# Attention block: a turned tile in every second step goes ahead of its scores and maximum, and three PSUM banks rotate

### What is the reference?

```python
def ref(x, norm_g, norm_b, qkv_w, qkv_b, proj_w, proj_b):      # x: (16, 512, 32, 32), s = 1024
    xf = x.reshape(b, c, s)
    xg = xf.reshape(b, 32, c // 32, s)
    mean = xg.mean(axis=(2, 3), keepdims=True)
    var = xg.var(axis=(2, 3), keepdims=True)
    xn = ((xg - mean) * rsqrt(var + 1e-5)).reshape(b, c, s) * norm_g[None, :, None] + norm_b[None, :, None]
    q, k, v = split(einsum('oc,bcs->bos', qkv_w, xn) + qkv_b[None, :, None], 3, axis=1)   # 8 heads of 64 each
    w = softmax(einsum('bhct,bhcs->bhts', q * scale, k * scale), axis=-1)                 # scale * scale = 1/8
    a = einsum('bhts,bhcs->bhct', w, v).reshape(b, c, s)
    return xf + einsum('oc,bcs->bos', proj_w, a) + proj_b[None, :, None]
```

### Which lines change?

The two banks of `turned` and the bank `dense` become three banks in rotation: the dense chunk of a period has the bank that the first turning of the next period begins with. The two steps of a period now differ. The even one keeps its order on every engine. In the odd one TensorE turns the tile first and then makes the scores, ScalarE is in the order of before (high halves, then exponential), and VectorE subtracts the low halves first and then takes the maximum. The inverted sums of the rows are turned by VectorE, in blocks of 32 by 32, instead of TensorE and ScalarE, and are written out by four transfers. The addition of the v bias to each half is left out; the bias is taken through the projection once, at the start, and added with the projection's own. The group sums use a bank of `scores`. Chunk ("k", part 1) now comes before ("q", part 1). The core of the diff:

```diff
         scores = psum("scores", [P, 2, S])
-        turned = psum("turned", [P, 2, HALF])
+        turned = psum("turned", [P, 3, HALF])
         att_acc = psum("att_acc", [P, HALF])
-        dense = psum("dense", [P, HALF])
...
+        def turned_bank(J, bank):
+            return turned[:, (2 * J + bank) % 3, :]
+        def dense_bank(J):
+            return turned[:, (2 * J + 2) % 3, :]
...
-            def turn_rows():
-                nc.tensor.transpose(dense[0:8, 0:P], recip[:, :], ident[:, :]).then_inc(rows_turned, 1)
...
+            def period(b, j, J, first, final):
+                c, chunk = 2 * j + 2, chunk_at(b, j)
+                scored = not (final and j == PERIODS - 1)
+                pe.wait_ge(probs_ready, 2 * J + 1)
+                if scored:
...
+                    score_tile(c)
+                if J == 0:
+                    pe.wait_ge(*drained(-1, BEFORE[-1]))
+                elif chunk_at(b, j - 1):
+                    pe.wait_ge(*drained(b if j else b - 1, chunk_at(b, j - 1)))
+                if J:
+                    pe.wait_ge(pT_lo, 4 * J - 1)
+                turn_tile(J, 0)
+                if J:
+                    pe.wait_ge(pT_lo, 4 * J)
+                if chunk:
+                    dense_chunk(b, chunk, dense_bank(J))
+                elif J >= 4:
+                    begin_half(b, j, J)
+                    attend(J // 4 - 1, 2 * (j % 4), False)
+                if (not final and 2 * j in (MEAN_STEP, VARIANCE_STEP)) or (first and 2 * j == FOLD_STEP):
+                    pe.wait_ge(probs_ready, 2 * J + 3)
+                    if first and 2 * j == FOLD_STEP:
+                        dense_chunk(b, (0, "f", 0, 0), scores[:, 0, 0:HALF])
+                    else:
+                pe.wait_ge(probs_ready, 2 * J + 2)
+                pe.wait_ge(pT_lo, 4 * J + 2)
+                turn_tile(J, 1)
+                if scored:
+                    score_tile(c + 1)
+                if J >= 4:
+                    if chunk:
+                        begin_half(b, j, J)
+                        attend(J // 4 - 1, 2 * (j % 4), False)
+                    attend(J // 4 - 1, 2 * (j % 4) + 1, j % 4 == 3)
...
+            def period(b, j, J, first, final):
+                scored = not (final and j == PERIODS - 1)
+                chunk = chunk_at(b, j)
+                turned_hi(J, 0, 0)
+                turned_hi(J, 0, 1)
+                if scored:
+                    exp_tile(b, 2 * j + 2)
+                if chunk:
+                    drain_dense(b, dense_count(b, *chunk[1:]), chunk, dense_bank(J))
+                if not final:
+                    normal_hi_at(b, 2 * j)
+                turned_hi(J, 1, 0)
+                turned_hi(J, 1, 1)
+                if scored:
+                    exp_tile(b, 2 * j + 3)
+                if not final:
+                    normal_hi_at(b, 2 * j + 1)
...
-            def scale_att(b, half):
-                dve.wait_ge(att_done, HB * b + half + 1)
-                dve.wait_ge(rows_in, 32 * (HB * b + half + 1))
-                if begun(count := HB * b + half):
-                    dve.wait_ge(att_lo, count)
+            def scale_att(half):
+                dve.wait_ge(att_done, half + 1)
+                dve.wait_ge(rows_in, 32 * (half + 1))
+                if begun(half):
+                    dve.wait_ge(att_lo, half)
                 nc.vector.tensor_tensor(att32[:, :], att_acc[:, :], recip_rows[:, :], ALU.mult).then_inc(att_scaled, 1)
-            def bias_att(b, half):
-                pair = half // 2
-                dve.wait_ge(att_scaled, HB * b + half + 1)
-                nc.vector.tensor_scalar(att32[:, :], att32[:, :], qkvb_sb[:, 2 * CT + pair:2 * CT + pair + 1], None,
-                                        ALU.add).then_inc(att_biased, 1)
...
-            def invert_sums(b, half):
-                dve.wait_ge(probs_ready, TB * b + 8 * half + 8)
-                if begun(count := HB * b + half):
-                    dve.wait_ge(rows_turned, count)
-                nc.vector.reciprocal(recip[:, :], row_sum[:, half % 2, :]).then_inc(recip_ready, 1)
...
+            def invert_sums(half):
+                dve.wait_ge(probs_ready, 8 * half + 8)
+                if begun(half):
+                    dve.wait_ge(rows_out, 64 * half)
+                else:
+                    dve.wait_ge(recip_clear, 1)
+                nc.vector.reciprocal(recip[:, 0:8], row_sum[:, half % 2, :]).then_inc(recip_ready, 1)
+                dve.wait_ge(recip_ready, half + 1)
+                nc.vector.transpose(recip_turned[:, :], recip[:, :]).then_inc(recip_blocks, 1)
+            def period(b, j, J, first, final):
+                scored = not (final and j == PERIODS - 1)
+                t = 2 * j
+                if j % 4 == 0 and J >= 8:
+                    scale_att(J // 4 - 2)
+                if scored:
+                    max_tile(b, t + 2)
+                turned_lo(J, 0, 0)
+                turned_lo(J, 0, 1)
+                if j % 4 == 1 and J >= 8:
+                    att_split_hi(J // 4 - 2)
+                chunk = chunk_at(b, j - 1)
+                if chunk and chunk[1] != "p":
+                    qkv_split_hi(b if j else b - 1, chunk)
+                if j % 4 == 0 and J >= 4:
+                    invert_sums(J // 4 - 1)
+                if not final:
+                    for n in [n for n, at in enumerate(NORMALISE_STEPS) if at == t]:
+                        normalise(b, n)
+                    if t in STATS_STEPS:
                         gn_stats(b, STATS_STEPS.index(t))
-                    for i, chunk in dense_of(first, final):
-                        if chunk[0] == t and chunk[1] == "g":
-                            (gn_mean, gn_variance)[chunk[3]](b, dense_base(b) + i)
...
+                if not final and t == MEAN_STEP:
+                    gn_mean_read(dense_count(b, "g", 0, 0), scores[:, 0, 0:HALF])
+                if not final and t == VARIANCE_STEP:
+                    gn_variance(b, dense_count(b, "g", 0, 1), scores[:, 0, 0:HALF])
+                turned_lo(J, 1, 0)
+                turned_lo(J, 1, 1)
+                if scored:
+                    max_tile(b, t + 3)
+                if not final and t in STATS_STEPS[1::2]:
...
-            def spread_rows(b, half):
-                sp.wait_ge(rows_kept, HB * b + half + 1)
-                sp.dma_start(recip_dram, recip_turned[:, :]).then_inc(rows_out, 16)
-                sp.wait_ge(rows_out, 16 * (HB * b + half + 1))
+            def rows_to_dram(half):
+                sp.wait_ge(recip_blocks, half + 1)
+                if half >= 2:
+                    sp.wait_ge(rows_in, 32 * (half - 1))
+                for k in range(4):
+                    sp.dma_start(recip_dram[half % 2][:, 32 * k:32 * k + 32], recip_turned[32 * k:32 * k + 8, :])\
+                        .then_inc(rows_out, 16)
+            def rows_from_dram(half):
+                sp.wait_ge(rows_out, 64 * (half + 1))
...
```

More of the change, by code:

```diff
@@ L97, in attention_block, with signals_of, chunk_at, dense_count @@
     FIRST_DENSE = len(BEFORE)
[L99 to L110, removed]
+    def signals_of(first, last):
+        kept = [d for d in DENSE if not (first and d[1] == "p") and not (last and d[2] == 4)]
+        if not last:
+            kept += [(MEAN_STEP // 2 + 0.5, "g", 0, 0), (VARIANCE_STEP // 2 + 0.5, "g", 0, 1)]
+        if first:
+            kept.append((FOLD_STEP // 2 + 0.5, "f", 0, 0))
+        return sorted(kept)
+    def chunk_at(b, j):
+        if j < 0:
+            return chunk_at(b - 1, j + PERIODS) if b else None
+        chunk = DENSE[j]
+        if (b == 0 and chunk[1] == "p") or (b == B - 1 and chunk[2] == 4):
+            return None
+        return chunk
+    def dense_count(b, kind, pair, part):
+        count = FIRST_DENSE + sum(len(signals_of(n == 0, n == B - 1)) for n in range(b))
+        return count + [d[1:] for d in signals_of(b == 0, b == B - 1)].index((kind, pair, part)) + 1
     with ExitStack() as ctx:
@@ L253, in attention_block, with in_order @@
         block = ctx.enter_context(nc.Block())
-        def in_order(batch):
+        def in_order(period):
             for b in range(B):
-                batch(b, b == 0, b == B - 1)
+                for j in range(PERIODS):
+                    period(b, j, PERIODS * b + j, b == 0, b == B - 1)
         @block.tensor
@@ L287, in dense_chunk @@
                     last = nc.tensor.matmul(bank[:, 0:CT], group_mean[:, :], src, start=True, stop=True)
+                elif kind == "f":
+                    pe.wait_ge(w_ready, len(W_PARTS) + 1)
+                    pe.wait_ge(v_bias_split, 2)
+                    for o in range(CT):
+                        for c in range(CT):
+                            last = split_product(bank[:, o:o + 1], lambda i: w_proj[:, i, c, o * P:(o + 1) * P],
+                                                 lambda i: v_bias[:, i, c:c + 1], c, CT)
                 elif kind == "v":
@@ L308, in dense_chunk @@
```

(198 more changed lines are left out.)

228 lines of the change are left out of this document (100 added, 128 removed), and 6 rows, old and new, of the table order.

### Where does the old version spend its time?

How to read it: one execution, slowest core, us unless ns; L and a number is a source line. 1 busy time by engine, 2 the same in 40 slices (tenths; PEclk the granted TensorE clock), 3 DMA queues, 4 the chain that set the end, 5 groups by cost and what they waited for, 6 DMA issues and landing times.

```text
span 3540.5 us, 92870 instructions
## 1 busy us (share of the span) xinstructions
PE 3482.4 (98%) x39616; PEld 1951.2 (55%) x39616; DVE 2976.3 (84%) x4423; ACT 2669.1 (75%) x4873; POOL 929.2 (26%) x794
## 2 busy tenths in 40 slices
PE   6999999999999999999999999999999999999998
PEld 3555555555555555555555555555555555555554
DVE  7888888888888888888888888888888888888885
ACT  5777777777777777777877777777777777777775
POOL 3122322323223232222322223232232322323222
PEclk9999999999999999999999999999999999999999
DMA  3122221222212222122221212222122221222112
GB/s 108 40 58 67 64 88 37 73 76 64 88 32 81 67 61 88 43 80 58 68 84 55 73 51 83 67 61 82 40 80 71 69 85 35 70 79 61 52 35 84
DMA packets 185884, 235.12 MB, mean 66 GB/s; under 512 B 18560, under 2 KB 112768, under 8 KB 185472
## 3 DMA queue, kind: packets, MB, share of 16 engines
q1 hardware_dynamic: 185472, 229.20, 21.9%
HBM read 136.33 MB, written 34.08 MB: 48 GB/s over the span
## 4 chain that ended last, share of the span: by engine, by line
PE 96%; DVE 2%; ACT 0%; issue 0%; POOL 0%; DMA 0%; POOLq 0%; SPq 0%; DVEq 0%
PE dense L266 39%; PE scores L330 21%; PE att_acc L340 20%; PE turned L352 15%; DVE pT L606 1%; PE dense L359 1%; DVE neg_max L599 1%; PE scores L266 0%; PE dense L287 0%; ACT pT L494 0%; POOL xn L776 0%; DVE stats L565 0%; DVE w_qkv L726 0%; DMA pT<-x 0%; DMA k_swap<-k_nat 0%
## 5 line engine op out<-in xcount | busy, mean ns | idle before, releaser
L599 DVE TENSOR_REDUCE neg_max<-scores 128x1 f32<-128x1024 f32 x1024 | 1251.6, 1222 | 505.2 <-PE scores L330 495.1
L494 ACT ACTIVATE pT<-turned 128x512 f16<-128x512 f32 x2048 | 1111.4, 594 | 538.5 <-PE turned L352 532.7
L606 DVE TENSOR_TENSOR pT<-turned,pT 128x512 f16<-128x512 f32 x2048 | 1308.3, 680 | 13.8 <-ACT pT L494 9.3
L483 ACT ACTIVATE probs<-scores,neg_max 128x1024 f32<-128x1024 f32 x1024 | 1145.0, 1118 | 11.1 <-DVE neg_max L599 11.0
L330 PE MATMUL scores<-k_nat,q_nat 64*128 64x512 f16 x3072 | 839.5, 380 | 4.3 <-DMA k_swap<-k_nat 2.8
L330 PE MATMUL scores<-k_swap,q_swap 64*128 64x512 f16 x3072 | 839.5, 380 | 0.0
L352 PEld LDWEIGHTS turned<-ident,probs 64*128 64x128 f32 x16384 | 644.9, 139 | 295.1 <-DVE pT L606 165.0
L340 PE MATMUL att_acc<-pT,v_sb 128*64 128x512 f16 x6144 | 764.6, 384 | 0.0
L352 PE MATMUL turned<-ident,probs 64*128 64x64 f32 x16384 | 695.5, 225 | 26.3 <-DVE pT L606 26.3
L266 PE MATMUL dense<-xn,w_qkv 128*128 128x512 f16 x3048 | 703.7, 381 | 1.4
L266 PEld LDWEIGHTS dense<-xn,w_qkv 128*128 128x128 f16 x3048 | 278.4, 98 | 321.0 <-issue 5.9
(11 more groups left out here) (65 smaller groups left out, 1701.3 us busy)
## 6 DMA issues: line engine op xcount, KB each, us to landing
x_in<-x SPq DMA_DIRECT2D x240, 256.0 KB, 3.4
q_swap<-q_nat SPq DMA_DIRECT2D x128, 256.0 KB, 3.7
recip_rows<-recip_dram SPq DMA_DIRECT2D x256, 128.0 KB, 3.0
resid<-x SPq DMA_DIRECT2D x128, 256.0 KB, 3.3
out<-out_sb SPq DMA_DIRECT2D x128, 256.0 KB, 2.4
k_swap<-k_nat SPq DMA_DIRECT2D x128, 128.0 KB, 2.4
att<-att_spare SPq DMA_DIRECT2D x32, 256.0 KB, 3.1
pT<-qkv_wT SPq DMA_DIRECT2D x3, 768.0 KB, 8.5
```

What stands on the lines that cost most here:

```text
L483: nc.scalar.activation(probs[:, t % 2, :], scores[:, t % 2, :], ACT.Exp, bias=neg_max[:, t % 4:t % 4 + 1], accum_out=row_sum[:, t // 8 % 2 ...
L494: nc.scalar.activation(pT[:, t // 8 % 2, 0, :, t % 2, q0:q0 + HD], turned[:, bank, :].rearrange("p (s q) -> p s q", q=HD), ACT.Copy).then_ ...
L599: nc.vector.tensor_reduce(neg_max[:, t % 4:t % 4 + 1], scores[:, t % 2, :], AX.X, ALU.max, negate=True).then_inc(max_ready, 1)
L606: split = nc.vector.tensor_tensor(part[1], turned[:, bank, :].rearrange("p (s q) -> p s q", q=HD), part[0], ALU.subtract)
```

### How fast was the old version?

| of the profiled execution | value |
|---|---|
| its own time; its span | 3542.22 us; 3540.5 us |
| PE busy | 3482.4 us (98%), granted clock 9 tenths or more in every slice, mean 0.997 |
| DVE, ACT, POOL busy | 2976.3 us (84%), 2669.1 us (75%), 929.2 us (26%) |
| first and last start of a turning matmul | 47.0 us and 3505.0 us |
| DVE reductions (maximum of a tile) | 1024, mean 1222 ns |
| ACT high half of normalised x | 120, mean 626 ns |
| chain that ended last | PE 96%, DVE 2% |

### What was expected?

It took a ring across engines, not TensorE's 6.64 us of work, to bound the kernel: 512 times 6.86 is 3512 us, plus 60 for copies, 47 before and 33 behind the loop, 3652 us; it named 3640 us, range 3575 to 3695.

### Faster or slower?

Slower: a run takes 5.0% more time than it did.

The changed kernel takes 3721.68 us, the median of four runs (3720.1 to 3723.77), beside 3543.41 us for the kernel before on the same chip: a ratio of 1.0503, 95% interval 1.0485 to 1.0521. It is 178 us slower. The prediction had 3640 us, 3575 to 3695.

What follows compares the result with a forecast made beforehand.

Steps and rivals of the forecast that it cites:

- That the kernel turns from TensorE's work to a ring of orders: Odd step: subtraction before maximum closes a loop over engines, 6.86 us a period against TensorE's 6.64; slower, chance 0.84.
- The length of the ring: Links from high halves through subtraction, maximum, exponential and turning, plus hand-overs, sum to 6.86 us a period, 512 times.
- a turning of 0.68 us: Ring link on TensorE between subtraction and next high halves: 0.68 us, from 695.5 us over 1024 tiles.
- about 0.1 for hand-overs: Ring term between engines: about 0.1 us a period, an estimate from the ACT start just behind the turning.
- What lengthens single periods: 120 copies of normalised x sit in the ring on ScalarE, each adding some 0.5 us: 60 us in all.
- The ends: Outside the loop: 47 us before it and 33 us behind it.
- the 33 us put behind the last turning: Time behind the loop, at the kernel's end: 33 us added to the sum.
- the sum of 3652 us: Whole kernel: 512 times 6.86 is 3512 us, plus 60 for copies, 47 before and 33 behind the loop.
- The named 3640: Whole kernel: the predicted time, 3640 us, range 3575 to 3695.
- What the change would give without the ring: TensorE's own work: 6.64 us a period, about 3485 us; rival of overlapping hand-overs about 3490 us, faster chance 0.13.
- What was expected of the waits: TensorE should wait for the subtraction at each period's second turning; ScalarE should show few waits for TensorE.

### Why the prediction had the side right and the size too small

The main cause: in the odd step VectorE subtracts before it takes the maximum. That closes a ring over three engines: maximum, exponential, high halves of the next even tile, their subtraction, turning of the odd tile, its high halves, their subtraction, and again the maximum. It takes 6.96 us a period, where the kernel before took 6.78 on average in the middle of its run, bounded by TensorE. With VectorE's two operations alone swapped back the changed kernel took 3560.1 us instead of 3721.7.

- **That the kernel turns from TensorE's work to a ring of orders: right, and shown.** The chain that ended last is 10% TensorE instead of 96%. Putting VectorE's order back took 161.6 us off, putting TensorE's alone back left 3717.9 us. Halving the maximum of the odd tiles, a link of the ring, took it to 3540.5 us; halving that of the even tiles, outside it, left 3721.9 us. The Trainium skill says (PSUM — Partial Sum Buffer, Engine vs sequencer instructions) that the queues of ScalarE and VectorE are strict FIFO; the trace agrees: with TensorE's order alone put back VectorE stood idle for 1.09 us ahead of the subtraction at 1639.76, though the scores that the maximum behind it reads had ended at 1638.40.
- **The length of the ring, forecast as 6.86 us: too small by 0.10, the largest miss.** The step that failed is one term of the sum of its links: a turning of 0.68 us (the mean busy time of a tile) and about 0.1 for hand-overs stood for 0.78 from the end of the subtraction to the next high halves. The trace has 0.15 to the start of the turning and 0.72 from there, 0.87. The exponential to the next high halves took 1.10, not 1.09, and the maximum to the exponential 1.25, not 1.23; the high halves to the subtraction (0.62, 0.63) and the subtraction itself (1.20, 1.29) came as read, within 0.01. Over 512 periods the 0.10 us is 51 us.
- **What lengthens single periods, forecast as 60 us: 78 us.** The forecast had only the 120 copies of normalised x on ScalarE, at 0.5 us each. Measured per image, the eight copies add 3.2 us, 48 us in all for 15 images; I counted too much there, as a copy behind the drain first uses up ScalarE's slack there (with it the period is 0.38 us longer, 7.34 against 6.96). What I left out adds more: the group sum, which TensorE now makes between the dense chunk and the turning that the ring needs, adds 0.5 us twice an image, 15 us, VectorE's other work overran its gap in two periods an image, 7 us. The first image adds some 6 us more than the others: there ScalarE and VectorE also split the projection weights (1.93 and 2.27 us).
- **The ends, forecast as 80 us: right.** Ahead of the first odd exponential lie 45.2 us and behind the start of the last 40.1; less one period, as there are 511 between them, and with the 1.8 us by which the kernel's time is longer than the span, that is 80. That it came out was in part luck: the 33 us put behind the last turning should have been 35.5 by the rows before (3540.5 less 3505.0). With these terms the sum of 3652 us becomes 3652 + 51 + 18, the 3721 measured. The named 3640 lay below its own sum for no reason of the profile, and the range was too narrow for a term that counts 512 times: 0.1 us in a ring link is 51 us.
- **What the change would give without the ring, forecast as about 3485 us: right in kind, the gain too small.** With both orders put back the kernel took 3465.8 us, 78.0 below the one before it, and TensorE's steady period is 6.61 us. The forecast took off the 128 turnings of sums, 35.1 us, and the 26.3 us for which turning matmuls had stood idle. It left out what the subtraction cost without such idle time: the weight loads of the turnings had waited 165.0 us for it in the kernel before and wait 27.5 us with both orders back, and the turnings, as many as before, are busy 675.7 us there instead of 695.5. Its own terms also add up to 3480 (512 times 6.64 and 80) and not 3485.
- **What was expected of the waits: right.** TensorE's waits for the subtraction came (185.7 us), and ScalarE's waits for the turning fell from 532.7 to 26.6 us. The idle time had moved ahead of the exponential, 1033.1 us.
- **An expectation behind the prediction that missed.** I held TensorE's new order for nearly free once the ring was open. With VectorE's order alone put back the kernel is still 94.3 us slower than with both. Some 51 us of it is the steady period's 0.10 us, and the trace splits that. 0.06 us is the turning ahead of the dense chunk, 0.65 us instead of 0.59: its weight loads start only 0.12 us after a subtraction that ends late, 0.03 us ahead of the first matmul instead of 0.21. The other 0.04 stays where no such wait is left: with the new orders and the maximum of the odd tiles halved the steady period is 6.65 us. What makes the same matmuls take these 0.04 us longer in the new order was not tried. The rest of the 94.3 us lies in longer periods, such as the 6.89 us where VectorE scales a weighted sum (0.68 us) ahead of a maximum and the subtraction behind it ends late; it was not split further.

### What carries over to other kernels?

When operations are put in another order, walk every engine's new order once around and add up each loop that closes, over engines and over the repeat: an engine that is 80% busy, as VectorE was, can set the pace if one of its operations stands in such a loop, and the same microseconds saved outside it are worth nothing. Swap one engine's order at a time; here the rest of the change, from the three banks to the path of the sums, was worth 78 us that the two orders hid. An engine's wait need not show on its matmuls: look at their weight loads too. Take hand-overs between engines from the start of the waiting instruction in the timeline, and give a term that repeats 512 times a range of its own.

### What did the runs show of the hardware?

- From the end of the subtraction on VectorE to a turning that waited for it went 0.15 us (1846.72 to 1846.87), while the exponential starts 0.04 us after the maximum that it waits for has ended (1849.42, and 1.21 for one of the two, to 1850.67). Hand-overs are not alike, and neither are those into TensorE: with its order alone put back, the turning followed the end of the same subtraction by 0.05 us (1638.33 to 1638.38), and the steady period was 6.90 us. Here the turning has to wait for an exponential as well, there that wait comes ahead of the scores; whether this makes the difference was not tried.
- Busy shares did not tell the pace: VectorE is 80% busy in the kernel that it holds back and 85% in the fastest one (3465.8 us). The Trainium skill says (Perfetto Trace Analysis, Identifying the Most-Contended Engine) that the engine with the highest occupancy is to be optimised first, and that occupancy is a fair measure for VectorE, ScalarE and GpSimd. The trace agrees only in part: of those three VectorE has the most, 80%, but with the maxima of the even tiles halved it fell to 72% and the time stayed at 3721.9 us.
- A wait that no matmul shows: a turning whose weight loads could start only 0.03 us ahead of it, behind a late subtraction, took 0.65 us up to the next chunk. With loads 0.21 us ahead it took 0.59.
- The same transposes, scores matmuls and dense chunk took TensorE 6.65 us a period with the turning right behind the dense chunk and 6.61 with the scores between them, both without a wait.
